# The root and the shift of a layer norm made by GpSimd in two instructions a tile, in place of one of VectorE

**Trace summary.** One profiled execution on the slowest core, in us unless ns is written; L12 is line 12 of the kernel. 1 busy time (PEld: TensorE's weight loads), 2 busy tenths in 40 slices (PEclk: granted clock), 3 DMA queues, 4 the chain that ended last, 5 costly groups with the idle time before them and its releaser, 6 DMA issues. The chain is left out here.

```text
span 9500.8 us, 99346 instructions
## 1 busy us (share of the span) xinstructions
PE 5899.9 (62%) x23034; PEld 4098.2 (43%) x23034; DVE 5434.1 (57%) x14259; ACT 2756.2 (29%) x9436; POOL 6523.3 (69%) x7315
## 2 busy tenths in 40 slices
PE   1777746666666665666656766456554444688885
PEld 0444423344444443444434444334343333566664
DVE  8403048887655565555655556444443333588888
ACT  0333346666322232111221112000010000366665
POOL 2777767776777746777467774677767777566664
PEclk6555567777788877888878888777775555688887
DMA  6111123334222223333333333333332222322222
GB/s 79 55 58 56 58 82 110 110 108 85 58 53 53 53 44 103 105 105 105 72 103 105 105 105 69 104 105 105 105 81 53 53 53 53 44 51 49 49 49 40
DMA packets 339066, 719.81 MB, mean 76 GB/s; under 512 B 121013, under 2 KB 175689, under 8 KB 338138
## 3 DMA queue, kind: packets, MB, share of 16 engines
q0 software_dynamic: 252928, 604.47, 25.7%
q1 hardware_dynamic: 85018, 105.97, 4.5%
q10 hardware_dynamic: 576, 3.48, 0.1%
HBM read 616.04 MB, written 97.44 MB: 75 GB/s over the span
## 5 line engine op out<-in xcount | busy, mean ns | idle before, releaser
L691 DVE TENSOR_TENSOR acc<-acc,ps 128x256 f32 (+3 forms) x4992 | 1883.6, 377 | 2665.6 <-PE ps L1040 2213.1
L1040 PE MATMUL ps<-rows,hot 128*128 128x256 f32 (+2 forms) x5824 | 1627.6, 438 | 1621.5 <-DMA rows<-table_gcn,index_dst 638.4
L875 POOL DMA_INDIRECT rows<-table_gcn,index_dst x2080 | 1974.7, 949 | 684.9 <-issue 606.5
L1040 PEld LDWEIGHTS ps<-rows,hot 128*128 128x128 f32 x5824 | 1248.8, 267 | 2080.1 <-issue 975.2
L921 ACT ACTIVATE ut<-u,fld 128x128 f16<-128x128 f16 x1664 | 576.7, 393 | 2597.7 <-DVE u L965 2590.0
L875 POOL DMA_INDIRECT rows<-table_gat,index_dst x832 | 785.5, 944 | 367.2 <-issue 240.9
L875 POOL DMA_INDIRECT rows<-table_lin,index_dst x832 | 785.1, 944 | 286.9 <-issue 239.2
L875 POOL DMA_INDIRECT rows<-table_mean,index_src x832 | 785.8, 945 | 259.0 <-issue 253.2
L610 POOL DMA_INDIRECT dst_rows<-pay,acc x782 | 763.8, 977 | 278.3 <-issue 223.1
L852 PE MATMUL ps<-prod,hot 128*128 128x257 f32 x1664 | 635.2, 538 | 484.4 <-DVE prod L817 351.7
L1012 PE MATMUL ps<-prod,ut 128*128 128x416 f16 x3328 | 895.0, 401 | 0.0
(11 more groups left out here) (301 smaller groups left out, 9153.9 us busy)
## 6 DMA issues: line engine op xcount, KB each, us to landing
fld<-dst_rows SPq DMA_DIRECT2D x104, 544.0 KB, 3.7
rows<-table_gcn,index_dst POOLq DMA_INDIRECT x2080
table_gcn<-acc SPq DMA_DIRECT2D x15, 1024.0 KB
rows<-table_lin,index_dst POOLq DMA_INDIRECT x832
rows<-table_mean,index_src POOLq DMA_INDIRECT x832
rows<-table_gat,index_dst POOLq DMA_INDIRECT x832
dst_rows<-pay,acc POOLq DMA_INDIRECT x782, 2.3
pay<-table_gcn,index_dst POOLq DMA_INDIRECT x624
```

The lines of the kernel that those rows point to most:

```text
L691: c.nc.vector.tensor_tensor(to, to, product, ALU.add).then_inc(c.added.sem, 1)
L875: pool.indirect_dma_start(to(q, j), None, table, bass.IndirectOffsetOnAxis(ap=c.idx[k][:, t:t + 1], axis=0)).then_inc(c.gathered[q % per]. ...
L1040: pe.matmul(c.ps[:, bank(q, j), 0:used], c.hot[:, r % 2, j, :], row_of(c, s, r, j, used), start=True, stop=True).then_inc(c.mm.sem, 1)
```

**Old kernel.**

- profiled execution: 9502.91 us
- its span: 9500.8 us
- PE busy: 5899.9 us (62%)
- DVE (VectorE) busy: 5434.1 us (57%)
- ACT (ScalarE) busy: 2756.2 us (29%)
- POOL (GpSimd) busy: 6523.3 us (69%)
- the second stage between convolutions, 4662 to 4784 us: PE, DVE, ACT, POOL busy: 69.5, 98.6, 65.6, 21.9 us

**Reference program.**

```python
def _gcn_conv(x, W, b, src, dst, norm, n_nodes):
    h = x @ W
    msg = h[src] * norm[:, None]
    out = jax.ops.segment_sum(msg, dst, num_segments=n_nodes)
    return out + b
def _layernorm(x, g, b):
    mu = jnp.mean(x, axis=-1, keepdims=True)
    var = jnp.mean(jnp.square(x - mu), axis=-1, keepdims=True)
    return (x - mu) * jax.lax.rsqrt(var + LN_EPS) * g + b
...
for W, b, a, g, beta in layers:          # three layers, 256 columns
    c = _gcn_conv(h, W, b, src, dst, norm, n_nodes)
    c = c * jax.nn.sigmoid(a)
    c = _layernorm(c, g, beta)
    h = jax.nn.elu(c)
return _gcn_conv(h, W3, b3, src, dst, norm, n_nodes)
...
x = _layernorm(x + _L1_gnn_ref(x, edge_index, ...), axis=-1)
```

**Modification.** VectorE no longer multiplies by the root and adds the shift. GpSimd does so behind each group's root, for each tile with one instruction that multiplies by the root and one that adds the shift; the multiplication of the next tile is issued before the addition of this one.

```diff
@@ -1433,14 +1433,6 @@
                 v.scalar_tensor_tensor(node(k), node(k), c.mv[:, k, 0:1], s.gain[l][:, :], ALU.subtract,
                                        ALU.mult).then_inc(m.centred.sem, 1)
 
-            def shifted(k):
-                g, i = cut_of(k)
-                if i == 0:
-                    dve.wait_ge(m.rooted.sem, m.rooted.n + g + 1)
-                dve.wait_ge(m.centred.sem, m.centred.n + k + 1)
-                v.scalar_tensor_tensor(node(k), node(k), c.rstd[:, k:k + 1], s.shift[l][:, :], ALU.mult,
-                                       ALU.add).then_inc(m.shifted.sem, 1)
-
             def join(g):
                 dve.wait_ge(m.powered.sem, m.powered.n + g + 1)
                 v.scalar_tensor_tensor(many(g), many(g), 0.0, power(g), ALU.max, ALU.add).then_inc(m.joined.sem, 1)
@@ -1459,8 +1451,6 @@
                 dve.wait_ge(m.multiplied.sem, m.multiplied.n + k + 1)
                 v.scalar_tensor_tensor(node(k), c.ps[:, 2 + k % slots, 0:HID], c.dinv[:, k:k + 1], s.b[l][:, :],
                                        ALU.mult, ALU.add).then_inc(m.taken.sem, 1)
-                for j in due(k, 3):
-                    shifted(j)
                 if i:
                     measure(k - 1)
                 if g >= 2 and i == min(4, CUTS[g + 1] - CUTS[g] - 1):
@@ -1469,8 +1459,6 @@
             cut_moments(c, s, st, NCUT - 1, HID)
             for k in range(CUTS[NCUT - 1], NT):
                 centred(k)
-            for k in range(CUTS[NCUT - 1], NT):
-                shifted(k)
             join(NCUT - 2)
             join(NCUT - 1)
 
@@ -1479,6 +1467,15 @@
             st = Steps(pool, c.pool)
             for g in range(NCUT):
                 cut_root(c, s, st, g)
+                pool.wait_ge(m.rooted.sem, m.rooted.n + g + 1)
+                for k in range(CUTS[g], CUTS[g + 1] + 1):
+                    if k < CUTS[g + 1]:
+                        pool.wait_ge(m.centred.sem, m.centred.n + k + 1)
+                        st(pool.tensor_scalar(node(k), node(k), c.rstd[:, k:k + 1], None, ALU.mult))
+                    if k > CUTS[g]:
+                        st.wait(but=1 if k < CUTS[g + 1] else 0)
+                        pool.tensor_tensor(node(k - 1), node(k - 1), s.shift[l][:, :], ALU.add
+                                           ).then_inc(m.shifted.sem, 1)
 
         @block.sync
         def _(sp):
```

**Forecast.** GpSimd's pace was to bound the three stages: 113 us against 94 before, up to 19 us a stage, taken as 14 after hidden gaps and a join, 42 in all, giving 9557 us, range 9500 to 9605.

**Effect.** The edit cost 0.75% of the run time.

The changed kernel takes 9580.84 us (median of 8 runs, 9571.47 to 9592.12) against 9510.34 us (8 runs) for the kernel before. The ratio is 1.0075, with a 95% interval of 1.0064 to 1.0086, so it is slower by 71 us, inside the predicted range and 24 us above the predicted 9557.

The account below looks back on a forecast made before the run.

Parts of the forecast that it names:

- VectorE gives up one instruction of 0.48 us a tile, 23 us a stage: Between convolutions, VectorE loses root and shift: 0.48 us for each of 49 tiles, mostly saved if nothing else changed.
- GpSimd's own work: Between convolutions: estimated 0.74 us addition plus 0.47 us multiplication a tile, 59 us for 49 tiles, plus 20 us of roots.
- The exclusion with VectorE: GpSimd and VectorE instructions reading two SBUF tiles exclude each other: centrings 23 us, five joins 11 us, 34 a stage.
- My 14 us a stage: Forecast net loss in each of the three stages between convolutions, taken from up to 19 us; 42 us in all.
- The sum for GpSimd, 113 us: Between a stage's first and last shift GpSimd needs 59 + 20 + 34 us, where the kernel before needs 94.
- The discount of 5 us for hidden gaps and the last join: From 19 to 14 us a stage: GpSimd's gaps hide some exclusion; the last join but one is worth some 2 us.
- ScalarE's fixed order: ScalarE's exponentials wait for shifts and hold up turned tiles, so GpSimd's pace becomes the stage's; no separate size given.
- The way to the other side: GpSimd's wide instructions shorter, excluding VectorE little: about 12 us a stage saved, 9479 us; faster was given 0.15.

**Why the prediction was right, and what was mis-sized.**

**The cause.** The change was forecast slower and is slower, by 71 us (0.75%). The main cause is that GpSimd became the bottleneck of the three stages between convolutions. It now needs 117.1 us from its first wide instruction (one on 256 columns) to its last in the second stage, where the shifts took 94.3 us on VectorE. Some 98 of the 117 us are its own work, and 19 are time in which VectorE's instructions shut it out. With the multiplication by the root left out, GpSimd keeping only the addition of the shift, the kernel took 9466.9 us, 34 us less than the 9501.2 of the kernel before beside it: VectorE's saving shows where GpSimd keeps up.

**VectorE gives up one instruction of 0.48 us a tile, 23 us a stage.** Right as a count, and it never shows. VectorE's busy time in the second stage fell by 7.5 us only (98.6 to 91.1), as GpSimd's wide instructions hold VectorE's: the small steps for the moments took 18 us instead of 10.6, the centrings 25.9 instead of 22.8. Its waits for TensorE grew from 12.9 to 35.6 us.

**GpSimd's own work.** I estimated 0.74 us for the addition, from rows at 8 and 50 columns; it takes 0.72. I estimated 0.47 us for the multiplication in the same way; it takes 0.92. This is the term that came out too small: 49 x 0.45 = 22 us a stage. Run without interruption a tile takes 1.59 us, so 49 tiles take 78 us and with 20 us of roots GpSimd needs 98 us by itself, more than the 94 that the kernel before had. Short rows did not carry over for the one-input kind: with a constant in place of the per-row root it still took 0.85 us. Why it is slower than the two-input addition was not tried.

The Trainium skill, "GPSIMD Engine Reference", section 4.1, calls one-input work on GpSimd "roughly line-rate" and two-input work about twice as slow as VectorE's; here the one-input multiplication is the slower of the two, and the measurement decides.

**The exclusion with VectorE.** I put 34 us a stage on it, 23 for the 49 centrings (the subtraction of the mean and multiplication by the gain) and 11 for five joins, each taken as a loss of its whole length. The mechanism held, the size of the centrings did not. A GpSimd instruction is held until VectorE's has ended, so it loses the overlap only: an addition that started 0.11 us into a centring of 0.46 took 0.95 us instead of 0.72. And most meet none: of 98 wide instructions of the second stage 21 were held beside centrings, for 4.3 us together, and 5 beside joins, for 10.0 us. The roots' small steps lost 5 us more (21.9 us busy against 16.9 with both freed), as they already did in the kernel before. Where GpSimd's instruction was there first, the centring was held instead, up to 0.951 us. With the gain in PSUM, so that the centring reads one tile from SBUF, the longest centring fell to 0.482 us, the three stages together got 25 us shorter, 8 us each against the 23 that I had counted, and the time came to 9539.8 us, a ratio of 1.0039 to the kernel before against 1.0075. With the joins freed in the same way as well, which leaves the exponential out of the sum, the stages got another 17 us shorter, and the ratio was 1.0031 (1.0021 to 1.004). The same two edits on the kernel before left it where it was (ratio 0.9999, 0.9989 to 1.0008).

The Trainium skill, "SBUF — State Buffer", section "SBUF: two separate sides", says that VectorE and GpSimd take a shared pair of ports exclusively, for a whole instruction, where the VectorE operation runs in a 2-port mode, or has two SBUF inputs and the GpSimd one reads SBUF. The trace agrees for centrings and joins: the interference goes when the second operand lies in PSUM, and the one that comes second waits until the first has ended (0.23 us late with 0.35 us of overlap, 2.04 with 2.16). VectorE's eight-column steps with one input were held as well, up to 0.75 us instead of 0.17; whether they ran in such a mode no run here shows.

**The sum.** In the three stages the kernel lost 57 us (355.0 to 412.4). The centrings' exclusion accounts for 25, the joins' for 17, and 16 remain with both gone (20 against the kernel before with the same two edits, whose stages took 350.3 us). So exclusion is the larger part of the loss. The times say the same: the ratio falls from 1.0075 to 1.0031, 42 of the 71 us, though what the joins add to it, 1.0039 to 1.0031, is within the noise. What remains is not GpSimd's own work alone. With centrings and joins freed, VectorE's small steps for the moments were still held, 21.5 us of the second stage against 10.6, and GpSimd waited for centrings that stand behind a join. No run frees those steps, so how the rest divides between them and GpSimd's own work stays open. The other 14 us of the 71 in the two profiled executions lie outside the stages, in code that the change doesn't touch: 6 us before the first stage and 9 after the third, 1 us less between them. The start of the first stage scattered by 24 us between profiles of kernels that are equal up to there; what makes these 14 us stays open.

**The step that failed.** My 14 us a stage were 19 by the stages and 24 by the times. The sum for GpSimd, 113 us between its first and last wide instruction, came near the 117 that were measured by luck, as two errors nearly cancelled: its own wide work took 78 us where I had 59, for the multiplication that was mis-sized, and the exclusion some 19 where I had 34, nearly all of it on the centrings. The discount of 5 us for hidden gaps and the last join was a guess; GpSimd's stretch grew by 23 us in the second stage and the stage by 19, 4 less. Of the 29 us by which 42 fell short of 71, 15 are in the stages and 14 outside, where the forecast had nothing.

**ScalarE's fixed order.** I said that its exponentials hold up the turned tiles and so hand on GpSimd's pace. They wait 34.5 us in the second stage, 5.4 before. With the exponentials three tiles and the joins two tiles later in the groups of eight the kernel took 9564.8 us (ratio 1.0067, 1.0051 to 1.0084) and the stages were 2 us shorter: the order carries the delay, and moving it this far does not take it away.

**The way to the other side** was that GpSimd's wide instructions would be short and exclude little, for 9479 us. It did not happen. With half of GpSimd's wide instructions left out the kernel took 9466.9 us, 34 us less than the kernel before; the forecast for this way was 36 less. So the size was right, and its condition did not hold: a tile takes 1.59 us, not less than the estimated 1.2.

**What to carry to other kernels.**

Before work is moved from a busy engine to an idle one, add up the second engine's whole chain between the same two points: its new instructions, its old ones in between, and what it is shut out for. Here 98 us of its own and 19 of exclusion met a budget of 94, though the engine was busy for 22 of 122 us before. Count exclusion by how often two instructions will overlap and for how long, not by the whole length of each. Time an instruction at its real width: a cost carried from 50 columns to 256 was right for one kind and half of the truth for the other. Where GpSimd and VectorE work side by side, an operand of VectorE that is read again and again, such as a gain, can lie in PSUM.

**What the runs showed that was not expected.**

- On GpSimd, 128 x 256 float32: adding two tiles 0.72 us, multiplying one by a per-row value 0.92, by a constant 0.85. VectorE did both steps in one instruction of 0.48 us.
- The exclusion works in both directions and hits small instructions hardest for their length: eight-column steps of VectorE's moments took up to 0.75 us instead of 0.17, those that read one tile too, and up to 1.79 us with centrings and joins freed.
- The one that comes second waits for the other's end. The loss was the overlap less 0.12 us both beside a centring (0.23 of 0.35 us) and beside a join (2.04 of 2.16).
- A one-time copy of the gain to PSUM ended the exclusion of the centrings, and the centring was no slower for it (median 0.465 against 0.469 us).
